# Layer 0's Chebyshev sum by Clenshaw's recurrence, with x times the weights made beside the pair tables

### Which function is being tuned?

```python
def _L0_gnn_ref(node_emb, edge_index, weights, bias):
    # N = 6250 nodes, 48 features, K = 16 terms, 206250 edges
    ...
    def lhat(v):
        return jax.ops.segment_sum(w[:, None] * v[src], dst, num_segments=N) + diag_w * v
    tx_prev = node_emb
    out = tx_prev @ weights[0]
    tx = lhat(node_emb)
    out = out + tx @ weights[1]
    for k in range(2, K):
        tx_new = 2.0 * lhat(tx) - tx_prev
        out = out + tx_new @ weights[k]
        tx_prev, tx = (tx, tx_new)
    out = out + bias
    return jax.nn.relu(out)
...
x = _layernorm(x + _L0_gnn_ref(x, edge_index, L0_gnn_weights, L0_gnn_bias), axis=-1)
x = _layernorm(x + _L1_gnn_ref(...), axis=-1)
x = _layernorm(x + _L2_gnn_ref(...), axis=-1)
x = _layernorm(x + _L3_gnn_ref(...), axis=-1)
```

### Which lines change?

The sum is computed from the highest term down: with y_k = x W_k, the recurrence is b_k = y_k + 2 L b_(k+1) - b_(k+2), and the result is y_0 + L b_1 - b_2. The terms are no longer stored, and the output stage's loads, transposes and products are gone; what is left there is the normalization and the table of layer 1. The products y_k for all 16 weights are made in the stage of the pair tables, between its own products, evicted by ScalarE and stored in seven transfers of 2.75 MB. In the recurrence, VectorE works on groups of seven blocks instead of single ones, the y of a group are loaded ahead of it, and at the start of a pass TensorE does the first 42 block products of three strips before it waits for the last group's parts.

```diff
-    cheb = dram("cheb", (P, NB, K, D), F32)
+    xw = dram("xw", (K, P, NB, D), F32)
...
-        ps = c1.enter_context(nc.psum_tensor("pair_ps", [P, 4096], F32))
+        ps = c1.enter_context(nc.psum_tensor("pair_ps", [P, 2048], F32))
+        CB, HK = 7, K // 2
+        w_y = sb("w_y", [D, K, D], F32, c1)
+        xT_y = sb("xT_y", [D, 2, P], F32, c1)
+        y_rows = sb("y_rows", [P, 2, K, CB * D], F32, c1)
+        turned_y = [c1.enter_context(nc.psum_tensor(f"turned_y{n}", [P, 512], F32)) for n in range(2)]
+        y_ps = [c1.enter_context(nc.psum_tensor(f"y_ps{n}", [P, 512], F32)) for n in range(2)]
...
+                def turn(b):
+                    if b > 1:
+                        pe.wait_ge(s_xT_y, b - 1)
+                    nc.tensor.transpose(turned_y[b % 2][0:D, 0:P], x_sb[:, b, :], eye[:, :]).then_inc(s_turn_y, 1)
+
+                def x_times_w(lo, hi):
+                    for b in range(lo, hi):
+                        if b + 1 < NB:
+                            turn(b + 1)
+                        pe.wait_ge(s_xT_y, b + 1)
+                        for n in range(2):
+                            if b > 0:
+                                pe.wait_ge(s_y_out, 2 * (b - 1) + n + 1)
+                            nc.tensor.matmul(y_ps[n][:, 0:HK * D], xT_y[:, b % 2, :],
+                                             w_y[:, n * HK:(n + 1) * HK, :].rearrange("f k o -> f (k o)"),
+                                             start=True, stop=True).then_inc(s_y_mm, 1)
+
+                def ended_before(n):
                     for lo in range(0, NT, BANK):
                         hi = min(lo + BANK, NT)
-                        mm = nc.tensor.matmul(ps[0:BLK, n * 2048 + lo:n * 2048 + hi], ones[0:NB, 0:BLK], ended[n][:, lo:hi],
-                                              start=True, stop=True)
-                mm.then_inc(s_mat, 1)
+                        mm = nc.tensor.matmul(ps[0:BLK, lo:hi], ones[0:NB, 0:BLK], ended[n][:, lo:hi], start=True, stop=True)
+                    mm.then_inc(s_mat, 1)
+                pe.wait_ge(s_tab, 1)
+                nc.tensor.matmul(ps[0:NB, 2047:2048], lower[0:NB, 0:NB], scan[:, JB - 1:JB], start=True, stop=True
+                                 ).then_inc(s_mat, 1)
+                pe.wait_ge(s_wy, 16 * K)
+                turn(0)
+                x_times_w(0, 4)
+                pe.wait_ge(s_tab, 2)
+                ended_before(0)
+                x_times_w(4, 8)
                 pe.wait_ge(s_tab, 3)
+                ended_before(1)
+                x_times_w(8, 14)
+                pe.wait_ge(s_tab, 4)
                 for b in range(KB):
-                    mm = nc.tensor.matmul(ps[:, 1536 + b * 32:1536 + b * 32 + LOAD], row_of[:, b * P:(b + 1) * P], load[:, :],
+                    mm = nc.tensor.matmul(ps[:, 512 + b * 32:512 + b * 32 + LOAD], row_of[:, b * P:(b + 1) * P], load[:, :],
                                           start=True, stop=True)
                 mm.then_inc(s_mat, 1)
-                pe.wait_ge(s_tab, 4)
+                x_times_w(14, 28)
+                pe.wait_ge(s_tab, 5)
                 nc.tensor.transpose(ps[:, 0:P], packed[:, :, :].rearrange("p n b -> p (n b)"), eye[:, :]).then_inc(s_mat, 1)
+                x_times_w(28, NB)
+
+            @block.scalar
+            def _(act):
+                def turned_of(b):
+                    act.wait_ge(s_turn_y, b + 1)
+                    if b > 1:
+                        act.wait_ge(s_y_mm, 2 * (b - 1))
+                    nc.scalar.activation(xT_y[:, b % 2, :], turned_y[b % 2][0:D, 0:P], ACT.Copy).then_inc(s_xT_y, 1)
+                turned_of(0)
+                for b in range(NB):
+                    if b + 1 < NB:
+                        turned_of(b + 1)
+                    c, v = b // CB, b // CB % 2
+                    if b % CB == 0 and c > 1:
+                        act.wait_ge(s_y_kept[v], 16 * (c // 2))
+                    for n in range(2):
+                        act.wait_ge(s_y_mm, 2 * b + n + 1)
+                        nc.scalar.activation(y_rows[:, v, n * HK:(n + 1) * HK, b % CB * D:(b % CB + 1) * D],
+                                             y_ps[n][:, 0:HK * D].rearrange("p (k o) -> p k o", o=D), ACT.Copy).then_inc(s_y_out, 1)
+                    if b % CB == CB - 1:
+                        act.wait_ge(s_y_out, 2 * (b + 1))
+                        act.dma_start(xw.rearrange("k p b o -> p k (b o)")[:, :, c * CB * D:(c + 1) * CB * D],
+                                      y_rows[:, v, :, :]).then_inc(s_y_kept[v], 16)
+                act.wait_ge(s_y_kept[0], 16 * 4)
+                act.wait_ge(s_y_kept[1], 16 * 3)
...
+                for j in range(K):
+                    k = K - 1 - j
+                    sp.dma_start(w_y[:, j, :], h["w0"][k % 2 * D:(k % 2 + 1) * D, k // 2, :]).then_inc(s_wy, 16)
...
-                def keep(k, slot):
-                    wait_alone(sp, s_term, NB * (k + 1), passed_sp)
-                    sp.dma_start(cheb[:, :, bass.ds(k, 1), :].rearrange("p b k f -> p b (k f)"),
-                                 term[:, slot, :, :]).then_inc(s_kept[slot], 16)
-
-                def rest_of_pass(n0):
-                    with sp.Fori(1, NB // U) as rr:
-                        for u in range(U):
-                            load(n0, rr, u, False)
-
+                def load_xw(k, rr, p):
+                    wait_alone(sp, s_xw_free, (k - 1) * NGR + rr + 1, passed_sp)
+                    sp.dma_start(xw_b[:, p, :, :].rearrange("p b o -> p (b o)"),
+                                 xw[bass.ds(k, 1), :, bass.ds(rr * U, U), :].rearrange("k p b o -> p (k b o)")
+                                 ).then_inc(s_xw[p], 16)
+
+                def group(k, rr, p, first):
+                    load_xw(k, rr, p)
+                    for u in range(U):
+                        load((k - 1) * NB, rr, u, first)
...
+                sp.dma_start(term[:, 0, :, :].rearrange("p b o -> p (b o)"),
+                             xw[0:1, :, :, :].rearrange("k p b o -> p (k b o)")).then_inc(s_last, 16)
+                sp.dma_start(b0[:, :], h["b0"]).then_inc(s_b0, 16)
                 with sp.If(sp.value_load(many[0:1, 0:1], min_val=0, max_val=1) == 0):
-                    for u in range(U):
-                        load(0, 0, u, True)
-                    rest_of_pass(0)
-                    keep(0, 0)
-                    with sp.Fori(0, (K - 2) // 2) as m:
-                        for odd in range(2):
-                            n0 = (m * 2 + 1 + odd) * NB
-                            for u in range(U):
-                                load(n0, 0, u, False)
-                            keep(m * 2 + 1 + odd, 1 - odd)
-                            rest_of_pass(n0)
+                    passes(group)
...
+                def strip(slot, gi, p, u, some):
+                    for s in some:
+                        mm = nc.tensor.matmul(of_strip(p, u, 0, W3), cbuf[:, u, s * P:(s + 1) * P],
+                                              parts[:, slot, s, :], start=(s == 0), stop=(s == NB - 1))
+                    return mm
...
+                def group(k, rr, p, slot, exact, first):
+                    gi = (k - 1) * NGR + rr
+                    wait_alone(pe, s_accfree, gi + 1, passed_pe)
+                    if not exact:
                         for u in range(U):
-                            n = (k - 1) * NB + rr * U + u
-                            if exact:
-                                strip(slot, (k - 1) * (NB // U) + rr, n, u)
-                            else:
-                                wide_strip(slot, n, u)
+                            wide_strip(slot, gi * U + u, p, u)
+                        return
+                    if first:
+                        for u in range(FIRST):
+                            wait_alone(pe, s_c[u], 16 * (gi + 1), passed_pe)
+                            strip(slot, gi, p, u, range(EARLY))
+                        wait_alone(pe, s_parts, NGR * k, passed_pe)
+                        for u in range(FIRST):
+                            strip(slot, gi, p, u, range(EARLY, NB)).then_inc(s_strip, 1)
+                    for u in range(FIRST if first else 0, U):
+                        wait_alone(pe, s_c[u], 16 * (gi + 1), passed_pe)
+                        strip(slot, gi, p, u, range(NB)).then_inc(s_strip, 1)
+
+                def one_pass(k, slot, p, exact):
+                    wait_alone(pe, s_parts, NGR * k - 1 if exact else NGR * k, passed_pe)
+                    group(k, 0, p, slot, exact, True)
+                    with pe.Fori(0, NGR // 2) as i:
+                        group(k, i * 2 + 1, 1 - p, slot, exact, False)
+                        group(k, i * 2 + 2, p, slot, exact, False)
...
+                dve.wait_ge(s_last, 16)
                 v0, r0 = scaled[:, 0, :, :], scaled[:, 1, :, :]
                 part0 = [parts[:, 0, :, i * D:(i + 1) * D] for i in range(3)]
```

(202 more changed lines are left out.)

83 lines of the change are left out of this document (23 added, 60 removed).

### Where does the old version spend its time?

One profiled execution on the slowest core, in us unless ns is written; L12 is line 12 of the kernel. 1 busy time (PEld: TensorE's weight loads), 2 busy tenths in 40 slices (PEclk: granted clock), 3 DMA queues, 4 the chain that ended last, 5 costly groups with the idle time before them and its releaser, 6 DMA issues. The chain is left out here.

```text
span 11635.8 us, 254859 instructions
## 1 busy us (share of the span) xinstructions
PE 8517.8 (73%) x67760; PEld 7118.4 (61%) x67762; DVE 6381.4 (55%) x25763; ACT 2428.0 (21%) x7376; POOL 6835.6 (59%) x7283
## 2 busy tenths in 40 slices
PE   5888888845555589999999879999997633333336
PEld 4666666611111189999999768888886433333336
DVE  8444444467778755555555156666665244444442
ACT  1333333324444400000000022222222000000000
POOL 2777777722222266676675147777774377777750
PEclk9999999976666699999999555555555555555557
DMA  4111111134444389898888222222222111111123
GB/s 165 32 32 32 32 32 32 32 104 148 149 147 142 121 238 264 265 265 263 266 265 262 83 49 51 51 51 51 51 51 36 37 21 21 21 21 21 21 40 116
DMA packets 916068, 1187.16 MB, mean 102 GB/s; under 512 B 547134, under 2 KB 735407, under 8 KB 909055
## 3 DMA queue, kind: packets, MB, share of 16 engines
q1 hardware_dynamic: 380818, 806.04, 23.2%
q0 software_dynamic: 211744, 150.26, 7.6%
q10 hardware_dynamic: 323406, 229.86, 6.7%
HBM read 878.67 MB, written 306.90 MB: 102 GB/s over the span
## 5 line engine op out<-in xcount | busy, mean ns | idle before, releaser
L1110 PE MATMUL acc<-parts,cbuf 128*128 128x144 bf16 x36015 | 2262.9, 227 | 73.0 <-DVE parts L1198 47.4
L1110 PEld LDWEIGHTS acc<-parts,cbuf 128*128 128x128 fp8e4 x36015 | 2260.6, 98 | 75.2 <-issue 75.2
L300 POOL DMA_INDIRECT sorted<-record_s,row_s x1616 | 1638.1, 1014 | 704.6 <-issue 701.9
L2217 POOL DMA_INDIRECT sorted<-record2c,row2c x1616 | 1553.3, 961 | 684.4 <-issue 526.2
L1376 POOL DMA_INDIRECT got<-u_table,ring x1668 | 1582.3, 949 | 516.0 <-issue 395.9
L1376 POOL DMA_INDIRECT got<-r_table,ring x1668 | 1582.1, 948 | 512.0 <-issue 474.3
L1752 PE MATMUL sum<-got,onehot 128*128 128x48 f32 x3336 | 801.0, 415 | 1311.6 <-issue 966.2
L1752 PEld LDWEIGHTS sum<-got,onehot 128*128 128x128 f32 x3336 | 742.8, 328 | 1369.8 <-issue 1007.1
L851 PE MATMUL acc_b<-at_dst,at_src 128*128 128x512 bf16 x2272 | 886.5, 552 | 782.1 <-DVE at_dst L955 318.5
L928 POOL CAST narrow_b<-wide_b 128x512 fp8e4<-128x512 f32 (+1 forms) x637 | 418.0, 658 | 1255.3 <-ACT wide_b L885 1253.0
L851 PEld LDWEIGHTS acc_b<-at_dst,at_src 128*128 128x128 bf16 x2272 | 279.7, 123 | 1389.3 <-issue 1356.2
(11 more groups left out here) (317 smaller groups left out, 13752.8 us busy)
## 6 DMA issues: line engine op xcount, KB each, us to landing
cbuf<-strips SPq DMA_DIRECT2D x784, 784.0 KB
counts<-wide_b ACTq DMA_DIRECT2D x98, 768.0 KB, 3.3
counts<-wide_b ACTq DMA_DIRECT2D x49, 1024.0 KB
strips<-narrow_b ACTq DMA_DIRECT2D x12, 3136.0 KB, 14.6
sorted<-fill_s SPq DMA_DIRECT2D x53, 688.0 KB
rec_b<-sorted SPq DMA_DIRECT2D x106, 344.0 KB
rec<-sorted SPq DMA_DIRECT2D x421, 86.0 KB
record_s<-in_attr ACTq DMA_DIRECT2D x404, 80.0 KB, 2.5
```

The costliest lines, as they stand in the source:

```text
L300: pool.indirect_dma_start(out=sorted1, out_offset=bass.IndirectOffsetOnAxis(ap=row[:, u, j:j + 1].bitcast(U32), axis=0), in_=record[:, u, ...
L1110: mm = nc.tensor.matmul(acc[u][:, 0:W3], cbuf[:, u, s * P:(s + 1) * P], parts[:, slot, s, :], start=(s == 0), stop=(s == NB - 1))
L2217: pool.indirect_dma_start(out=self.out, out_offset=bass.IndirectOffsetOnAxis(ap=self.row[:, b, t:t + 1].bitcast(U32), axis=0), in_=self.re ...
```

### What were the times without the change?

| | |
|---|---|
| time, median of 3 (lowest to highest) | 11640.25 us (11634.91 to 11643.6) |
| the profiled execution's own time | 11637.53 us |
| its span | 11635.8 us |
| TensorE busy | 8517.8 us (73%) |
| GpSimd busy | 6835.6 us (59%) |
| VectorE busy | 6381.4 us (55%) |
| ScalarE busy | 2428.0 us (21%) |

### What was predicted before the run?

The prediction took TensorE to bound the three stages touched: 11640 - 263 (output stage) - 42 (recurrence) + 130 (pair stage) = 11465 us, range 11390 to 11530.

### Did it help?

Faster: a run takes 1.1% less time than it did.

The changed kernel takes 11522.47 us (median of four, 11513.51 to 11525.05), against 11641.92 us for the kernel before in the same session: a ratio of 0.9894, interval 0.9882 to 0.9905. The profiled execution has a span of 11518.1 us, 117.7 us less than the one of before.

A forecast was written before the change was run, and what follows sets the result against it.

The forecast's parts named there:

- The output stage: Output stage: its block loop goes, GpSimd's gather, a copy and the 18 us store remain; 263 us saved.
- The pair stage: Pair-table stage: 98 float32 products, 128 us, and 49 transposes, 25 us, partly in TensorE's idle time; 130 us added.
- The prediction's other case: Stage of the pair tables: were the clock to rise, 65 us added instead of 130.
- The recurrence: Recurrence: TensorE stays the limit, early products run during VectorE's chain at term boundaries; 42 us off.
- The way to slower: Recurrence: held strip buffers make loads fall behind, each of 15 passes loses 12 us; 11687 us; chance of slower 0.03.

### Why was the prediction right in direction and 57 us too low?

The main cause of the measured 119 us is a trade. The loads of the terms and TensorE's float32 transposes and products of the output stage are gone: that stage went from 358.1 to 98.5 us, 259.6 us less, and with these alone left out of the kernel before, the time fell by 254 us. Against it the stage of the pair tables grew from 62.1 to 200.8 us, 138.7 us more, since x times the weights runs there on TensorE, whose busy time in the stage rose by 155.6 us; only 17 us of that fell into time in which it had been idle.

**The output stage.** The prediction said that GpSimd's gather and the store of the table would hold what is left, 263 us saved. It was 259.6; the gather and the store end the stage in the trace.

**The pair stage.** The prediction added 130 us: 128 for 98 float32 products at 1.30 us each and 25 for the transposes of x, less what would fall into TensorE's idle time. It was 138.7. The products took 143.0 us, 1.46 us each, and the transposes 19.8. The price was taken from products with 512 columns, 3.39 ns a column; the 384-column ones took 3.8, since an instruction does not shrink quite as its columns do (1057 ns for 512 columns, 844 for 384). With the same products in bf16 they took 39.1 us, 0.40 us each, and the kernel was 95 us faster, so the products' form is the cost, and evictions and stores come second. The Trainium skill (FP8 and Floating Point Precision, TensorE Precision Notes) gives a true float32 product four passes through the array; the 3.7 times measured here comes near that. The prediction's other case, in which the clock rises and only 65 us are added, did not come.

**The recurrence.** This is the step that failed: the prediction took off 42 us for the waits at term boundaries, where TensorE, in the kernel before, stood 14 times for VectorE's last parts, 47.4 us in all. The stage became only 10.9 us shorter. That the chain of a group on VectorE hides behind the 126 products that TensorE now does early is right: without them the kernel took 82 us more, with 14 waits of 6.5 us on average. But two costs of the change's form were not in the sum. First, at six of the 14 boundaries TensorE stood still for 4 us, 23.6 us in all. Those are the ones where its outer loop jumps back. The loop body became some three times as long, as one pass now has three unrolled groups of seven strips and not one, and instruction fetches rose from 9 to 134 packets. With the loop unrolled the stalls were gone and the time fell by 34.6 us. The Trainium skill (Runtime: NRT & Kernel Launch, Instruction fetch mechanics) says that a taken branch whose target isn't held at the engine must wait for a fetch; the trace agrees, with a fetch of 16 KB at 4736.3 us inside the stall from 4735.7 to 4739.6. Second, the first strip loads stood behind a y load that waited for a signal given at the end of VectorE's preparation, so that TensorE started 28.2 us into the stage and not 16.5. With the signal given early it started at 18.7. The 47.4 us gained, less 23.6 for the stalls and 11.7 for the start, leave 12 us, near the 10.9 by which the stage shrank. After five of the six stalls the clock also fell for a while, which cost 1.2 to 2.8 us each time; the kernel before had such losses too, and the products' busy time in the recurrence is nearly the same in both, 2262.9 and 2263.7 us.

**The way to slower**, in which loads fall behind because three strip buffers are held for 8 us, didn't come: TensorE waited for a strip only at the start.

The prediction is short by 57 us in all. Some 31 us of it are the recurrence, 9 the pair stage and 3 the output stage. The rest are the build, layer 1 and the last layers, which took 14 us more in the profiled execution after the change. The build and the last layers took as much more in an execution that had the code of before there, so the runs do not show it to be a cost of the change. The measured time lies near the upper end of the range of 11390 to 11530 us, as the 42 us of the term boundaries brought only 10.9.

### What carries over to other kernels?

Work moved into an earlier stage is free only as far as the engine that does it is idle there for other reasons; here TensorE had 36 of 62 us free and was given 156 more, of which only 17 found room there. When a loop body is unrolled further, count what its jump back costs beside what the unrolling saves, and look for waits that no semaphore ended at loop ends. A wait on a signal that an engine gives late in its program holds up every load queued behind it, even those that didn't need it.

### What did the runs show of the hardware?

Of the six stalls of 3.7 to 4.1 us at the jumps back, five were followed by a stretch below full clock (0.60 in a window of 4 us behind one of them), in which the 200 products behind the stall took 1.2 to 2.8 us longer than at full speed; one stall, of 3.95 us, was not. Where all 14 boundaries waited 6.4 us or more, because the early products were left out, each cost another 1.4 to 2.6 us in this way. Of the kernel before's 14 waits of 3.2 to 3.6 us, only four did.

PEclk reads 1.00 in the pair stage, but its products don't fit that. What an instruction of a float32 product takes at either level can be read in layer 1 of the kernel before, from products of 256 columns: two windows with their granted clock (0.50 and 0.99), and the instructions in each (shortest, median and longest, ns).

```profile
6806.00:6811.00 5.00, 4.95 (x21) 3.76 (x22) 1.85 (x12) 3.63 (x7) 3.81 (x4) 0.50 0.28 65
6811.00:6818.00 7.00, 5.29 (x41) 4.17 (x39) 3.16 (x13) 3.14 (x7) 5.39 (x6) 0.99 0.26 55
L1506 PE MATMUL hid_p<-attrT,w x4: 617/634/713, 6807.4 to 6810.5; 83*96 83x256 f32 x4
L1506 PE MATMUL hid_p<-attrT,w x5: 376/381/617, 6810.5 to 6816.9; 83*96 83x256 f32 x5
```

In the pair stage, those of 512 columns before the change and those of 384 after it:

```profile
L656 PE MATMUL pair_ps<-ended,ones x16: 470/1057/1058, 2370.1 to 2381.1; 49*32 49x512 f32 x12, 49*32 49x160 f32 x4
L670 PE MATMUL y_ps<-w_y,xT_y x196: 844/844/1007, 2368.4 to 2548.5; 48*128 48x384 f32 x196
```

The medians for 512, 384 and 256 columns, 1057, 844 and 634 ns, lie on one line, 210 to 213 ns for each 128 columns, with the 634 of the window at 0.50 and not the 381 of the one at 0.99. So the reading of 1.00 can't be taken as granted in this stretch: the products ran at the lower of the two levels. None of the 196 instructions took less than 844 ns, although TensorE was busy without a break for the 179 us up to 2549.
